# Two grouped attentions: queries prepared and turned in halves around the keys, and the query norm's mean and term taken into the logarithm

## What was changed

The mean and the small term of the query and key norm leave VectorE: the logarithm on ScalarE takes the scale 1/8 and a bias tile `term` of 1e-6. The first 8 query heads and the keys are normalised one behind the other, the keys are finished first, then this half of the queries; the second half comes behind them, with the copy of `kT` between its two steps. TensorE turns the keys, then the first query half, and the second half between the first and the second group of scores. ScalarE writes the third part by halves, and moves the second half of `qT` behind the second exponential.

```diff
--- before.py
+++ after.py
@@ -528,6 +528,7 @@
     pT = m.a0_weights[:, :, :, 0:W]
     ov = sb("ov", [P, 2, SEQ])
     rec = sb("rec", [P, NT, KV])
+    term = sb("term", [P, 1])
     o = sb("o", [P, NT, KV, 4, HD])
     oT = sb("oT", [P, SEQ])
     base = sb("base", [P, NT * D])
@@ -593,6 +594,8 @@
             last.then_inc(back_ready, 1)
 
         def turn_queries(half):
+            pe.wait_ge(q_ready, half + 1)
+            pe.wait_ge(third_ready, half + 1)
             for j in range(2):
                 for t in range(NT):
                     heads = slice(KV * (2 * half + j), KV * (2 * half + j + 1))
@@ -618,19 +621,18 @@
             last.then_inc(p_ready, 1)
         gap.tensor(pe)
         keep_warm(nc, m, 0, 14)
-        pe.wait_ge(q_ready, 1)
-        pe.wait_ge(third_ready, 1)
-        turn_queries(0)
         pe.wait_ge(k_ready, 1)
         for t in range(NT):
             last = nc.tensor.transpose(ps_kT[:, t * P:(t + 1) * P], st[:, t, HEADS:QK, :].rearrange("p h f -> p (h f)").bitcast(F32), m.ident)
         last.then_inc(kT_turned, 1)
-        turn_queries(1)
-        keep_warm(nc, m, 0, 1)
+        turn_queries(0)
+        keep_warm(nc, m, 0, 2)
+        pe.wait_ge(kT_ready, 1)
         pe.wait_ge(consts_ready, 1)
-        pe.wait_ge(kT_ready, 1)
         for g in range(GROUPS):
             scores(g)
+            if g == 0:
+                turn_queries(1)
             if g in (2, 4, 6):
                 values(g // 2 - 1)
             if g in (3, 5, 7):
@@ -663,20 +665,28 @@
         nc.scalar.activation(squares[:, :, :], ps_p[1][:, :, 0:QK * HD], ACT.Square).then_inc(sq_ready, 1)
         gap.scalar(act, 1)
         act.wait_ge(ss_ready, 1)
-        nc.scalar.activation(inv[:, :], ss[:, :], ACT.Ln)
+        nc.scalar.activation(inv[:, :], ss[:, :], ACT.Ln, bias=term[:, :], scale=1.0 / HD)
         nc.scalar.drain()
         nc.scalar.activation(inv[:, :], inv[:, :], ACT.Exp, scale=-0.5).then_inc(inv_ready, 1)
         gap.scalar(act, 2)
-        act.wait_ge(normed_ready, 1)
-        nc.scalar.activation(st[:, :, 0:HEADS, 2 * HD:3 * HD], normed[:, :, 0:HEADS, :], ACT.Copy).then_inc(third_ready, 1)
-        for half in range(2):
+        def third(half):
+            act.wait_ge(normed_ready, half + 1)
+            heads = slice(HEADS // 2 * half, HEADS // 2 * (half + 1))
+            nc.scalar.activation(st[:, :, heads, 2 * HD:3 * HD], normed[:, :, heads, :], ACT.Copy).then_inc(third_ready, 1)
+
+        def move_queries(half):
             act.wait_ge(qT_turned, half + 1)
             nc.scalar.activation(qT[:, 2 * half:2 * half + 2, :].rearrange("p j f -> p (j f)"), ps_qT(half), ACT.Copy).then_inc(qT_ready, 1)
+        third(0)
+        third(1)
+        move_queries(0)
         for g in range(GROUPS):
             act.wait_ge(s_ready, g + 1)
             if g >= 4:
                 act.wait_ge(av_ready, g // 2 - 1)
             nc.scalar.activation(pT[:, g % 4, :, :], ps_s(g)[:, :, 0:W], ACT.Exp, scale=float(HD) ** -0.5).then_inc(e_ready, 1)
+            if g == 1:
+                move_queries(1)
             if g in (2, 4, 6):
                 move_values(act, g // 2 - 1)
         move_values(act, 3)
@@ -701,6 +711,7 @@
                 dve.wait_ge(rms_ready, t + 1)
                 nc.vector.tensor_scalar(tile(m.Z, t), tile(m.H1, t), rms[:, t:t + 1], None, ALU.mult).then_inc(z_ready, 1)
         dve.wait_ge(m.loaded["a0"], m.total["a0"])
+        nc.vector.memset(term[:, :], 1e-6)
         nc.vector.tensor_copy(ident16[:, :], m.ident)
         nc.vector.tensor_scalar(hidden[:, 0:W if local else P], m.window_mask if local else m.causal_mask, 1.0, 30000.0,
                                 ALU.subtract, ALU.mult)
@@ -715,33 +726,38 @@
         nc.vector.tensor_copy(va[:, :, :, 0:HD], ps_p[0][:, :, QK * HD:192].rearrange("p t (g f) -> p t g f", g=KV))
 
         dve.wait_ge(sq_ready, 1)
-        nc.vector.tensor_reduce(ss[:, :], squares[:, :, :].rearrange("p t (h f) -> p (t h) f", f=HD), AX.X, ALU.add)
-        nc.vector.drain()
-        nc.vector.tensor_scalar(ss[:, :], ss[:, :], 1.0 / HD, 1e-6, ALU.mult, ALU.add).then_inc(ss_ready, 1)
+        nc.vector.tensor_reduce(ss[:, :], squares[:, :, :].rearrange("p t (h f) -> p (t h) f", f=HD), AX.X, ALU.add).then_inc(ss_ready, 1)
+        nc.vector.drain()
         nc.vector.tensor_tensor(out[:, :, :, :, 0], turns[:, 0, :, :, :], turns[:, 1, :, :, :], ALU.subtract)
         nc.vector.tensor_tensor(out[:, :, :, :, 1], turns[:, 2, :, :, :], turns[:, 3, :, :, :], ALU.add)
         nc.vector.drain()
         dve.wait_ge(inv_ready, 1)
         slot = lambda heads, k: st[:, :, heads, k * HD:(k + 1) * HD]
-        keys, queries = slice(HEADS, QK), slice(0, HEADS)
+        keys, halves = slice(HEADS, QK), (slice(0, HEADS // 2), slice(HEADS // 2, HEADS))
 
         def normalise(heads):
             n = heads.stop - heads.start
             return nc.vector.tensor_tensor(normed[:, :, heads, :], rot[:, :, :].rearrange("p t (h f) -> p t h f", f=HD)[:, :, heads, :],
                                            inv[:, :].rearrange("p (t h) -> p t h", t=NT)[:, :, heads].unsqueeze(3).to_broadcast([P, NT, n, HD]), ALU.mult)
-        normalise(queries).then_inc(normed_ready, 1)
-        nc.vector.drain()
-        nc.vector.tensor_copy(slot(queries, 0), normed[:, :, queries, :])
-        nc.vector.drain()
-        nc.vector.tensor_tensor(slot(queries, 1), normed[:, :, queries, :], slot(queries, 0).bitcast(F32), ALU.subtract).then_inc(q_ready, 1)
+
+        def rest_of(heads, k):
+            return nc.vector.tensor_tensor(slot(heads, k), normed[:, :, heads, :], slot(heads, 0).bitcast(F32), ALU.subtract)
+        normalise(halves[0]).then_inc(normed_ready, 1)
         normalise(keys)
         nc.vector.drain()
+        nc.vector.tensor_copy(slot(halves[0], 0), normed[:, :, halves[0], :])
         for k in (0, 1):
             nc.vector.tensor_copy(slot(keys, k), normed[:, :, keys, :])
         nc.vector.drain()
-        nc.vector.tensor_tensor(slot(keys, 2), normed[:, :, keys, :], slot(keys, 0).bitcast(F32), ALU.subtract).then_inc(k_ready, 1)
+        rest_of(keys, 2).then_inc(k_ready, 1)
+        rest_of(halves[0], 1).then_inc(q_ready, 1)
+        normalise(halves[1]).then_inc(normed_ready, 1)
+        nc.vector.drain()
+        nc.vector.tensor_copy(slot(halves[1], 0), normed[:, :, halves[1], :])
         dve.wait_ge(kT_turned, 1)
         nc.vector.tensor_copy(kT[:, :], ps_kT).then_inc(kT_ready, 1)
+        nc.vector.drain()
+        rest_of(halves[1], 1).then_inc(q_ready, 1)
         for j in range(4):
             dve.wait_ge(back_ready, j + 1)
             back = ps_back.rearrange("p (t k f) -> p t k f", t=NT, f=STRIP)
```

## What the kernel has to compute

```python
def qk_norm(x):
    return x * jax.lax.rsqrt(jnp.mean(x * x, axis=-1, keepdims=True) + EPS)   # EPS = 1e-06

def local_gqa_attn(x, wq, wk, wv, wo):          # global_latent_attn: the same, causal, keys and values by a latent
    q = split_heads(x @ wq, H)                  # H = 16, HD = 8, KVH = 4
    k = split_heads(x @ wk, KVH)
    v = split_heads(x @ wv, KVH)
    q, k = (rope(q, BASE_L), rope(k, BASE_L))
    q, k = (qk_norm(q), qk_norm(k))
    k, v = (repeat_kv(k), repeat_kv(v))
    ...
    return merge_heads(sdpa(q, k, v, mask)) @ wo
x = hidden
x = x + global_latent_attn(rmsnorm(x, norm1_w), g_wq, g_kv_down, g_k_up, g_v_up, g_wo)
x = x + local_gqa_attn(rmsnorm(x, norm2_w), l_wq, l_wk, l_wv, l_wo)
```

## Where the time went without the edit

| what | us |
|---|---|
| median of 3 runs | 358.02 |
| the runs | 345.68, 358.97, 358.02 |
| the profiled execution | 344.54 |
| its span, slowest core (all: 339.3 to 342.4) | 342.4 |
| PE busy | 309.5 (90%) |
| DVE busy | 185.8 (54%) |
| ACT busy | 148.6 (43%) |
| POOL busy | 63.9 (19%) |

### One profiled run, no edit

The page is one execution under the profiler, slowest core; times in us unless marked ns, Lnnn a source line. Parts: engine busy times, 40 slices in busy tenths (PEclk is TensorE's granted clock), DMA queues, the critical chain, the costliest instruction groups (busy, mean ns, idle before and its releaser), DMA issues.

```text
span 342.4 us, 6281 instructions; the slowest of 8 cores (339.3 to 342.4 us)
## 1 busy us (share of the span) xinstructions
PE 309.5 (90%) x2296; PEld 263.6 (77%) x2296; DVE 185.8 (54%) x609; ACT 148.6 (43%) x324; POOL 63.9 (19%) x95
## 2 busy tenths in 40 slices
PE   0998979979899999999999989998899999899996
PEld 0898558569799776789899967887789986876574
DVE  3866136133776699676661222667663237576166
ACT  2417814724261565333054635655334443315632
POOL 1042972711189300200100020000010011300010
PEclk9999989969999999999999999999999999997899
DMA  6980000009640000091000005434100000000000
GB/s 154 283 268 18 2 0 3 2 2 312 194 142 1 0 2 0 0 316 55 2 1 2 2 1 153 150 128 153 34 1 3 2 0 0 3 0 2 0 2 15
DMA packets 9478, 20.58 MB, mean 60 GB/s; under 512 B 1092, under 2 KB 7400, under 8 KB 8808
## 3 DMA queue, kind: packets, MB, share of 16 engines
q1 hardware_dynamic: 9448, 20.19, 19.3%
HBM read 16.90 MB, written 3.28 MB: 59 GB/s over the span
## 4 chain that ended last, share of the span: by engine, by line
PE 60%; DVE 16%; issue 5%; ACT 5%; DMA 5%; POOL 4%; POOLq 3%; DVEq 2%; SPq 0%; ACTq 0%; PEldq 0%
PE psum L108 9%; PE psum L1124 8%; PE psum L37 3%; PE psum L38 3%; PE psum L39 3%; PE psum L1928 2%; PE psum L2011 2%; PE psum L973 2%; DMA a_shifted<-a_scratch 2%; DVE X L1295 2%; DMA a_scratch<-a_pos 1%; PE psum L1686 1%; POOL m_w_low L1889 1%; POOLq L1936 1%; DMA w_f_w<-in_f_w 1%
## 5 line engine op out<-in xcount | busy, mean ns | idle before, releaser
L108 PE MATMUL psum<-w_columns 128*128 128x128 f32 x480 | 65.8, 289 | 0.1
L108 PEld LDWEIGHTS psum<-w_columns 128*128 128x128 f32 x480 | 62.0, 205 | 1.4 <-issue 0.4
L162 POOL TENSOR_TENSOR a_xn_inv<-a_xn_mv,w_columns 128x1 f32<-128x1 f32 x6 | 3.3, 546 | 82.0 <-DVE a_xn_mv L141 82.0
L1165 ACT ACTIVATE m2b_hid<-psum,w_columns 128x256 f32<-128x256 f32 x32 | 12.6, 476 | 13.6 <-PE psum L39 13.6
L1165 ACT ACTIVATE m2a_hid<-psum,w_columns 128x256 f32<-128x256 f32 x32 | 12.6, 476 | 13.3 <-PE psum L39 13.3
L2065 ACT ACTIVATE a_p<-a_p,a_nmax 128x256 f32<-128x256 f32 x16 | 8.0, 501 | 18.0 <-DVE a_nmax L2095 18.0
L1124 PE MATMUL psum<-w_m_w,m2b_hid 128*128 128x128 f32 x128 | 15.7, 276 | 0.0
L1124 PE MATMUL psum<-w_m_w,m2a_hid 128*128 128x128 f32 x128 | 15.7, 276 | 0.0
L1124 PEld LDWEIGHTS psum<-w_m_w,m2b_hid 128*128 128x128 f32 x128 | 14.9, 192 | 0.2
L1124 PEld LDWEIGHTS psum<-w_m_w,m2a_hid 128*128 128x128 f32 x128 | 14.9, 192 | 0.2
L1519 DVE TENSOR_TENSOR_SCAN a_clamped<-a_clamp_coef,a_bounds 128x512 f32<-128x512 f32 x12 | 14.3, 1198 | 0.0
(11 more groups left out here) (596 smaller groups left out, 797.9 us busy)
## 6 DMA issues: line engine op xcount, KB each, us to landing
a_scratch<-a_pos SPq DMA_DIRECT2D x8, 384.0 KB, 2.7
shared<-in_m_w SPq DMA_DIRECT2D x1, 2048.0 KB, 8.1
w_m_w<-in_m_w SPq DMA_DIRECT2D x1, 2048.0 KB
a_shifted<-a_scratch SPq DMA_DIRECT2D x8, 256.0 KB, 2.9
shared<-in_m_up SPq DMA_DIRECT2D x1, 1792.0 KB, 10.9
a_w<-in_a_w SPq DMA_DIRECT2D x1, 1024.0 KB, 11.4
w_a_w_rel<-in_a_w_rel SPq DMA_DIRECT2D x1, 1024.0 KB, 8.1
a_w<-in_m_pick SPq DMA_DIRECT2D x1, 896.0 KB, 13.4
```

The costliest lines, as they stand in the source:

```text
L108: nc.tensor.matmul(m.psum[:, bank, 0:P], m.ident, m.ones, start=True, stop=True)
L1165: last = nc.scalar.activation(hid[:, e % 2, c * SEQ:(c + 1) * SEQ], ps_up(e)[:, c * SEQ:(c + 1) * SEQ], ACT.Gelu, bias=m.m2_b1[:, e * C + ...
```

## Measured

The changed kernel is slower: 365.88 us median of 4 runs (362.86 to 383.17) against 351.85 us median of 4 runs (345.45 to 358.97) for the kernel before.

What follows compares the result with a forecast made beforehand. VectorE, then transposes, were taken to bound the stretch before the scores, TensorE the loop. First attention -0.27 + 0.47, second -0.31 + 0.47, together +0.4 us: 358.4 us predicted, range 345.5 to 360.0 us.

Steps and rivals of the forecast that it cites:

- the stretch ahead of the scores: From inverse norms to first scores in both attentions: waits run through VectorE, then the transposes; no size given.
- The first scores: Both attentions: first scores about 2.9 us behind the first normalisation instead of 3.20, 0.27 us gained per attention.
- the warming matmuls: Second attention: they end at 57.58 us, later than the keys would be ready, taking back about 0.2 us.
- The logarithm: Query norm: about 0.26 us from the dropped step's start to the logarithm, collectable only in the second attention.
- Turning and copying the second half inside the loop: Loop over the groups: query transposes and ScalarE's copy delay exponentials and first values, 0.45 to 0.5 us not given back.
- The step that failed is the sum: Both attentions: first +0.2 us, second +0.16 us, together +0.4 us, a tenth of a per cent.
- its parts for the second attention: Second attention: -0.31 us ahead of the scores and +0.47 us in the loop, summed to +0.16 us.
- the keys done 0.86 us earlier: Before the loop: keys done 1.26 us after the first normalisation starts, with half the queries ahead, instead of 2.12.
- The way to slower that was named: Loop: ScalarE, with copy and two exponentials in a row, holds TensorE in later groups; 1 us per attention, 360 us.

## Review

### Why the prediction was wrong

The prediction was 358.4 us, no change: +0.4 us for the two attentions together. The lowest time rose by 17.4 us. The main cause is a semaphore that the change moved in time without touching its consumer. GpSimd starts its side work (splitting weights, a residual's sum, the next block's weights) when the keys are ready. In the kernel before, nothing of the preparation was left to VectorE then but the copy of the keys out of PSUM, which took 0.42 us beside GpSimd. With the keys ahead of the second query half, GpSimd's instructions of 0.7 to 2.4 us ran beside three steps of VectorE between SBUF and SBUF, which took 2.46, 1.11 and 1.94 us in the first attention and 0.84, 3.57 and 0.75 us in the second. With GpSimd held back until the second half was done and everything else of the change kept, these steps took 0.28, 0.23 and 0.29 us in both attentions and the kernel's lowest time was 345.20 us beside 344.35 us for the kernel before. With GpSimd let go early in the kernel before, when the queries and not the keys were done, and nothing else changed, it was 367.20 us.

The Trainium skill, page "SBUF — State Buffer", section "Who interferes with whom", says that VectorE and GpSimd share one pair of SBUF ports as an exclusive lock: a VectorE instruction with two SBUF inputs, against a GpSimd instruction that reads SBUF, or a copy or cast in a mode that uses both ports, fully blocks while GpSimd holds it. The trace agrees: each of the six stretched steps ended 0.08 to 0.15 us behind the end of a GpSimd instruction, and the copy from PSUM took its usual 0.41 us. One of the six, the cast of 3.57 us, outlasted three GpSimd instructions and not one. That it is these ports, and not something else that the two engines share, is the page's account; the runs show the blocking alone.

Point by point:

- That VectorE and then the transposes bound the stretch ahead of the scores, and TensorE the loop, was right for the kernel before. In the changed kernel TensorE waited 2.98 and 3.83 us for VectorE ahead of the first scores.
- The first scores were put 2.9 us behind the first normalisation instead of 3.20. That was right where GpSimd was held back: 2.94 us in both attentions. In the changed kernel it was 5.40 and 6.25 us. The 0.2 us that the warming matmuls were to take back in the second attention did not show.
- The logarithm was to start 0.26 us sooner in the second attention (the trace of the kernel before has 0.22 us from the start of the dropped step to the logarithm), and no sooner in the first, where ScalarE is still copying weights. Both were near: counted from the start of the sum of squares it starts 0.53 us on instead of 0.78 in the second, and 0.80 instead of 0.81 in the first. But with its scale and bias tile it takes 0.33 us and not 0.24, which the prediction put at nothing, so from the sum to the first normalisation only 0.14 us was gained in the second attention (1.22 us instead of 1.36), and in the first 0.09 us was lost (1.47 instead of 1.38).
- Turning and copying the second half inside the loop was to cost 0.45 to 0.5 us. That was right: with GpSimd held back the loops took 13.56 and 12.89 us, 0.51 and 0.50 us more than before.
- The step that failed is the sum. (That its parts for the second attention make -0.33 us and not -0.31 is nothing beside it.) It had the terms of VectorE, TensorE and ScalarE and none for GpSimd, though it had the keys done 0.86 us earlier itself (1.26 us behind the first normalisation and not 2.12), and this is what releases GpSimd. The missing term was the blocked steps of VectorE, 2.21 and 3.05 us ahead of the scores and some 1.5 us in the first loop (2.0 us with the gaps filled, less the 0.5 us of the order).
- A second missing term came from the first: the clock. In the changed kernel TensorE idled from 34.6 to 37.4 us and again ahead of 39.4 us, and from 71.0 to 74.6 us; its granted clock fell to 0.50 (1.2 GHz) between 38 and 39 us and again between 76 and 77 us, and stayed there to the end of each loop. With these stretches filled by matmuls whose result nobody reads, and the blocked steps as long as they were, the loops took 15.05 and 13.18 us instead of 21.76 and 18.96, and the kernel's lowest time was 353.24 us. Of the 20.4 us that the slowest core lost in the two attentions, 12.6 us were the clock and 7.8 us the blocked steps with the order. The Trainium skill, page "TensorE: Matmul & The Clock Gate", section "What's actually happening", puts it that the throttled clock is the default and that activity releases it; the run with filled gaps agrees, 1.00 and 0.96 against 0.53 and 0.54.
- The way to slower that was named, ScalarE falling behind in the loop, did not happen: with GpSimd held back each loop grew by 0.5 us, and TensorE's busy time in it by as much (11.12 us instead of 10.61, and 10.77 instead of 10.27).

Without the block the change brings about what the prediction's parts sum to. With GpSimd held back the windows show 0.16 and 0.40 us less ahead of the two loops, counted from the sum of squares, and 0.51 and 0.50 us more in them: 0.45 us in all, where +0.4 us was forecast. The measured times, 345.20 and 344.35 us, agree but don't resolve it.

### What to carry to other kernels

When a step is moved earlier, list who waits for its semaphore, on every engine, and ask what those will then run beside; an idle engine's side work isn't free, as GpSimd's was not here. Keep GpSimd work off the stretches in which VectorE's SBUF steps are on the critical path, by waiting on the last of them. And price a stall of TensorE ahead of a loop by what the loop costs at half its clock too: here, with stalls of 3 to 4 us ahead of two loops, that was 12.6 us on the slowest core, more than the stalls.

### What the runs showed that was not expected

A blocked VectorE step did not always get its turn at the end of the GpSimd instruction it met. In the first attention each of the three steps waited for one (2.46, 1.11, 1.94 us), but the cast in the second started beside the 1.56 us instruction and ended only behind the third one, 3.57 us later, though GpSimd passed from one instruction to the next twice in between. The durations were the same to 0.02 us on all eight cores. In the kernel before with GpSimd let go early they were not: in its second attention the two casts and the subtraction took 4.33 and 1.06 us on one core and 0.75 and 3.59 us on another. Why a step gets in at some changes of instruction and not at others stays open.
